# TensorE's pair loop written out with constant waits, in a perceiver layer in one kernel

**Trace summary.** The page is one execution under the profiler, slowest core; times in us unless marked ns, Lnnn a source line. Parts: engine busy times, 40 slices in busy tenths (PEclk is TensorE's granted clock), DMA queues, the critical chain, the costliest instruction groups (busy, mean ns, idle before and its releaser), DMA issues. The chain is left out here.

```text
span 665.2 us, 26000 instructions
## 1 busy us (share of the span) xinstructions
PE 615.4 (93%) x9051; PEld 522.8 (79%) x9051; DVE 518.2 (78%) x1576; ACT 419.8 (63%) x1144; POOL 286.0 (43%) x581
## 2 busy tenths in 40 slices
PE   4979999999999999999985899879999999999996
PEld 3769999999998998999874798757777777777774
DVE  5745888888888888788875867578988889888973
ACT  4747888888888888888884556335544445544432
POOL 5214445445334544533443232134444555454523
PEclk9998999999999999999996899979999999999999
DMA  7421122112112211211100000000000000000000
GB/s 227 140 72 46 40 54 55 43 43 55 43 36 55 55 39 47 55 40 39 32 9 18 1 0 1 2 1 9 10 8 8 8 16 8 8 8 8 8 17 17
DMA packets 46561, 23.06 MB, mean 35 GB/s; under 512 B 20860, under 2 KB 46016, under 8 KB 46528
## 3 DMA queue, kind: packets, MB, share of 16 engines
q1 hardware_dynamic: 46464, 22.62, 12.5%
q0 software_dynamic: 64, 0.00, 0.0%
HBM read 20.51 MB, written 2.10 MB: 34 GB/s over the span
## 5 line engine op out<-in xcount | busy, mean ns | idle before, releaser
L732 ACT ACTIVATE PR<-SC,neg_max 128x257 f32<-128x257 f32 x256 | 128.1, 510 | 0.0
L772 DVE TENSOR_SCALAR_CACHE_REDUCE SC<-pb 128x257 f32<-128x257 f32 x256 | 97.9, 420 | 21.5 <-PE pb L864 21.0
L864 PE MATMUL pb<-KR,QB 64*128 64x258 f32 x768 | 82.5, 307 | 1.7 <-PEq L309 0.5
L663 POOL COPY PL<-PR 128x4 f32<-128x4 f32 x64 | 12.2, 191 | 160.2 <-ACT PR L732 160.2
L778 DVE COPY PTs<-pb 128x512 f32<-128x512 f32 x64 | 43.9, 686 | 29.5 <-PE pb L878 29.5
L864 PEld LDWEIGHTS pb<-KR,QB 64*128 64x128 f32 x768 | 59.6, 189 | 5.0 <-DVE SC L772 3.7
L878 PE MATMUL pb<-ident,PR 64*128 64x64 f32 x1024 | 58.1, 229 | 5.8 <-ACT PTs L739 1.4
L1540 ACT ACTIVATE weighted<-pb,gw 128x256 f32<-128x256 f32 x64 | 26.8, 472 | 50.8 <-PE pb L967 50.8
L878 PEld LDWEIGHTS pb<-ident,PR 64*128 64x128 f32 x1024 | 46.8, 139 | 14.6 <-issue 11.9
L235 PE MATMUL pb<-KVh,TR 64*128 64x256 f32 x512 | 58.1, 294 | 0.0
L180 DVE SCALAR_TENSOR_TENSOR KR<-pb,bk,KR 128x512 fp32r<-128x512 f32 x64 | 47.7, 747 | 13.0 <-ACT KR L170 13.0
(11 more groups left out here) (247 smaller groups left out, 1881.0 us busy)
## 6 DMA issues: line engine op xcount, KB each, us to landing
CXl<-in_ctx_dram SPq DMA_DIRECT2D x64, 128.0 KB, 2.5
CXh<-in_ctx_dram SPq DMA_DIRECT2D x64, 64.0 KB, 2.4
X<-in_x_dram SPq DMA_DIRECT2D x4, 512.0 KB, 4.4
OT<-in_L_ffn_w_dram SPq DMA_DIRECT2D x16, 128.0 KB, 2.1
out_dram<-X SPq DMA_DIRECT2D x16, 128.0 KB, 1.7
QT<-n_L_ffn_w_shared_in_dram SPq DMA_DIRECT2D x1, 512.0 KB, 7.5
QT<-in_L_ffn_w_shared_dram SPq DMA_DIRECT2D x1, 512.0 KB, 7.3
wqraw<-in_L_xattn_Wq_dram SPq DMA_DIRECT2D x1, 256.0 KB, 3.8
```

Source lines behind the costliest of these rows:

```text
L732: nc.scalar.activation(PR[k][:, g, :], SC[k][:, g, :], ACT.Exp, bias=neg_max[k][:, g:g + 1], scale=-1.0, accum_out=sums[par][:, g, k:k + 1 ...
L772: nc.vector.tensor_scalar(SC[k][:, g, :], psS[r][:, 0:S], -CLAMP, CLAMP, ALU.max, ALU.min, accum_out=neg_max[k][:, g:g + 1]).then_inc(clip ...
L864: last = nc.tensor.matmul(psS[h][:, 0:SP_], q, KR[k][ROWS[h], c, kb, x, :], start=m == 0, stop=m == 2)
```

**Starting point.**

| | before |
|---|---|
| median of 3 runs | 666.64 us (665.64 to 666.95) |
| profiled execution | 667.01 us, span 665.2 us |
| granted TensorE clock, mean | 0.972 |
| TensorE matmuls busy | 615.4 us (93%), 9,051 |
| weight loads busy | 522.8 us (79%), 9,051 |
| VectorE busy | 518.2 us (78%) |
| ScalarE busy | 419.8 us (63%) |
| GpSimd busy | 286.0 us (43%) |
| DMA | 23.06 MB, mean 35 GB/s |

**Reference program.**

```python
q = (layernorm(x) @ Wq + bq)        # 64 x 32 x 256, split in 16 heads
k = ctx @ Wk + bk                   # 64 x 257 x 256
v = ctx @ Wv + bv
attn = einsum('bhqd,bhkd->bhqk', q, k) * 16 ** -0.5
attn = softmax(clip(attn, -10000, 10000))
x = x + einsum('bhqk,bhkd->bqhd', attn, v).reshape(64, 32, 256) @ Wo + bo
x = x + self_attention(layernorm(x))      # causal, with a distance decay
x = x + experts(layernorm(x))             # shared SwiGLU and 8 experts, top 2
```

**Patch.** TensorE alone runs its 28 middle steps as written-out code: the step's number is a Python integer, so each wait is on a constant. The other engines keep their loops. Three of the `apart(pe)` calls, each an empty instruction of its own between a wait and the transposes behind it, are gone, in the written-out steps and wherever else these functions are called.

```diff
@@ transpose_low
                     pe.wait_ge(t_crossed, n * 2 + 1)
-                apart(pe)
                 for x in range(2):
@@ over_pairs
                 for j in range(2):
                     step(0, j, j)
-                with eng.Fori(1, NG - 1) as i:
-                    for j in range(2):
-                        step(i, j, i * 2 + j)
+                if eng is nc.tensor:
+                    for p in range(2, NP - 2):
+                        step(p // 2, p % 2, p)
+                else:
+                    with eng.Fori(1, NG - 1) as i:
+                        for j in range(2):
+                            step(i, j, i * 2 + j)
                 for j in range(2):
                     step(NG - 1, j, (NG - 1) * 2 + j)
```

**Estimate beforehand.** The prediction took TensorE to set the pace in the pair loop, with the other engines slack; savings of 3.5 + 4 + 2, some 9.5 us, gave a forecast of 657 us, with a range of 648 to 668 us.

**After the run.** The kernel now needs 0.66% less time.

The changed kernel takes 661.33 us (median, 658.48 to 663.84) against 665.64 us (664.44 to 667.2) of the kernel before in the same comparison: a ratio of 0.9934, with a 95% interval of 0.9914 to 0.9954. That is 4 us faster, inside the range, and about half of the 9.5 us that the prediction's sum came to.

A forecast was written before the change was run, and what follows sets the result against it.

The forecast's parts named there:

- the 9.5 us that the prediction's sum came to: Whole saving forecast: 3.5 us at the loop jump, 4 us of listed issue holes, 2 us of unlisted short holes.
- That the kernel was faster by over 0.2%, at 648 to 668 us: Forecast sign and range around 657 us; faster by over 0.2% was given 0.74.
- So the other engines have some 3 us of slack per turn: Pair loop: VectorE busy 16.13 us and ScalarE 16.45 us of a 19.50 us turn, so shortening TensorE's row shortens the kernel.
- until a real wait on VectorE or ScalarE appears: Limit set on the gain from shortening TensorE's row in the pair loop; no size given.
- TensorE sets the pace: Pair loop: TensorE bounds a turn of two pairs, with matmuls busy 19.29 of 19.50 us.
- 3.5 us for the jump at the turn's end: Score weight loads stood still 13 times, 3.7 us, where the loop jumps back; nearly all expected back.
- sums on registers ahead of each wait, the separate empty instructions behind waits: TensorE sequencer work between matmuls that the change removes, seen as small holes; no separate size given.
- 4 us of the 7.9 us put down to issue: Holes ahead of transposes (6.4 us) and weighted sums (1.5 us); about half expected back, since transposes also wait for evictions.
- The 6.4 us of holes ahead of the transposes: Weight loads of probability transposes stood still 28 times, once per step, from 60 to 330 us; put down to issue.
- the second term: The 4 us in the sum 3.5 + 4 + 2: about half of 7.9 us of holes before transposes and weighted sums.
- Code fetching as the strongest danger, 687 us: Written-out code: 25 more packets at 1.2 us each lose 30 us; slower by over 0.2% was given 0.18.

**Why the prediction was right in time and sign, and half wrong in its reasons.**

The main cause of the measured 4 us: waits that had been instructions of their own, between a semaphore and the transposes behind it, now ride on the transposes' weight loads. Written out, on constants and without a jump, but with these waits apart again (192 instructions more), the kernel took 667.2 us against 661.33. That is 5.9 us (5.5 us by the ratios to the kernel before), or some 30 ns for each instruction, and no less than the whole gain. What kept the gain at about half of what was forecast is VectorE: in every second step it works for 5.2 us without a break, up to the clip that empties the bank for TensorE's next scores, and a turn of two steps fell only from 19.5 to 19.3 us. With 1.1 us of VectorE's work moved from that step to the other, at no less work in all, the change gave 9.0 us (664.60 to 655.63).

- *That the kernel was faster by over 0.2%, at 648 to 668 us:* right; 661.33.
- *"So the other engines have some 3 us of slack per turn":* this step failed. The 3 us were a sum over two unlike steps. In the changed kernel VectorE was idle for 2.3 us of the short step, 1.14 us of it at a stretch, and for 0.9 us of the long one, where it ran from 307.19 to 312.43 us without a break, up to the clip that TensorE waits for. The prediction had set "until a real wait on VectorE or ScalarE appears" beside its sum and given it no price; it was about half of the gain.
- *"TensorE sets the pace", read from matmuls busy for 19.29 of 19.50 us:* nearly right for the kernel before, where the same move of VectorE's work was worth about 1 us (664.60 us). It stopped being so in every second step once TensorE's own row got shorter. In a window of 19.50 us matmuls were then busy for 18.58 us, and the turn took 19.3 in place of 19.5 us. The Trainium skill says in "Perfetto Trace Analysis", section "Identifying the Most-Contended Engine", that the busy share of matmuls is no good measure of how close a kernel is to roofline, the most that the engine could do; the trace agrees: at 99% busy there were 9 us to be had with the same matmuls.
- *3.5 us for the jump at the turn's end:* wrong. The trace of before named VectorE's clip as what ended those 13 holes, and the prediction set that aside because they stood where the loop jumps. The clip was read out at 316.77 us and TensorE loaded at 316.82. Without any jump they were 13 still, 5.6 us in place of 3.7. With the jump kept and VectorE's transpose and product moved out of that step, none was listed.
- *"sums on registers ahead of each wait":* no gain from them is shown, and no price. With the loop gone and the waits still apart the kernel took 667.2 us, 0.17% above the kernel before, with 323 instructions fewer; but 112 waits that had stood on register instructions had then become instructions of their own.
- *"the separate empty instructions behind waits", 4 us of the 7.9 us put down to issue:* right as a cause, but not by those holes. In the traces what each call leaves is a semaphore instruction that holds the wait. The 6.4 us of holes ahead of the transposes went altogether, but they stayed away when the waits were put back and the time rose to 667.2 us; what came back is weight loads that overlap less, busy for 268.1 us in place of 262.2. The 1.5 us ahead of the weighted sums turned into 12.2 us of waits for evictions. Those are not the price either: with the eviction moved ahead they went, 10.6 us of waits for another operation of VectorE came, and the time stayed at 660.75 us.
- *9.5 us in all:* near what TensorE's shorter row gave once VectorE had room, 9.0 us, but partly by luck: 3.5 us of it were given to the jump, and the holes of the second term weren't what was saved. How the 9.0 us divide between the separate waits and the register sums was not tried.
- *Code fetching as the strongest danger, 687 us:* it didn't come. 40 packets more were fetched, and not 25; the loop holds 14 turns of 386 matmuls, some 5,400 and not 4,000. The intervals between weighted sums still kept to 9.37 to 9.40 and 9.92 to 9.95 us, but for those at the ends of the written-out part.

**What to carry to other kernels.**

Where a wait sits as an instruction of its own between the stages of an engine that is full, letting it ride on the instruction it guards was worth some 30 ns each time here. Writing the loop out gave nothing by itself (667.2 us); whether the waits could have ridden in the loop too was not run. Before a slack is put into a sum, read it step by step and not as a mean over a turn: an engine that is idle for 17% of a turn can still bound half of the steps, and moving its odd work into the other half can be worth more than the change itself. A large total of waits is not a price: rows of 12.2 and 8.6 us here gave way to others when an eviction was moved, and the time stayed the same.

**What the runs showed of the hardware that was not expected.**

A jump over a long body is dear and one over a short body isn't to be seen. Two turns of 14 steps, with one jump back over seven times the code of the usual two-step turn, left TensorE still for 3.0 us at the jump and made that step 4.2 us longer (13.90 against 9.7); the branch itself took 3.66 us in the trace. The near jumps of the two-step loop took 0.21 to 0.24 us, and once VectorE's work was moved no hole was listed behind them. The two-step loop fetched 20 packets of code in the whole run, the long one 63. The Trainium skill says in "Runtime: NRT & Kernel Launch", section "Instruction fetch mechanics", that a jump to code outside the fetched window must wait for it to be fetched, and that code in a straight line is fetched ahead; both agree with these runs. The same section would have loops on the engine written out where possible for that reason; for the two-step loop no run here shows a gain by that: written out without the change to the waits, the kernel was no faster (667.2 us).
